# Later spills, earlier x tiles and chunk products by quarters in a fused recurrent and gated block

## The diff under test

The first half's resident tiles of h are spilled after the whole wo stage, in descending order, rather than one by one within it. Tiles 4 and 5 of the second half's x are fetched into the two `xl` buffers as soon as h1 is done. The load of B moves from step 8 to step 14 of the second half's wo stage, chunk 0 of x to behind the first gate tile, and chunk 1 from before chunk 0 to behind the third gate tile; the chunk steps move accordingly, and so does the sum over B. Each quarter of a chunk has a semaphore of its own, and the products wait by quarters. The tables of powers are built in the second half's v stage alone, with their scratch in another place.

```diff
-STARTS = [2, 5, 8, 11, 14, 16, 18, 20]
+STARTS = [3, 6, 9, 12, 14, 16, 19, 21]
...
+def xh_no(s, d):
+
+    if s == 0:
+        return d if d < 8 else None
+    return None if d in (4, 5) else 8 + d if d < 4 else 6 + d
...
-    tA, tB = arF(96, 256), arF(97, 256)
+    tA, tB = arF(136, 256), arF(137, 256)
...
+    def o_tile(s, d):
+
+        if xh_no(s, d) is None:
+            return x0[d] if s == 0 else xl[d % 2]
+        return xh[xh_no(s, d) % 4]
+
+    def spill_sem(s, d):
+
+        if xh_no(s, d) is None:
+            return (spilled_x0, 128) if s == 0 else (spilled_xl[d % 2], 16)
+        return spilled[xh_no(s, d) % 4], 16 * (xh_no(s, d) // 4 + 1)
...
+                    if i == 0 and k % 4 == 0:
+                        E.wait_ge(xc_in[xc_buf[c]][k // 4], 16 * xc_use[c])
...
-                if s == 0 and j == 1:
+                if s == 0 and j == 2:
                     E.wait_ge(rms_dve, 2)
                     b_sums()
...
-                    table_level(e - 4)
                     h2_scale(0, e - 4)
+                if s == 1 and e >= 3:
+                    for t in range(2 * (e - 3), 2 * (e - 2)) if e < 6 else [e]:
+                        table_level(t)
...
-        def xh_load(n):
-
+        def xh_load(s, d):
+
+            n = xh_no(s, d)
+            if n is None:
+                E.wait_ge(h1_rdy, 2 * NK)
+                E.dma_start(out=xl[d % 2], in_=rows_of(xT, d, s)).then_inc(xl_in[d % 2], 16)
+                return
             if n >= 4:
+                prev = [(t, k) for t in range(2) for k in range(NK) if xh_no(t, k) == n - 4][0]
                 E.wait_ge(spilled[n % 4], 16 * (n // 4))
-                E.wait_ge(hsq_rdy, (hsq_no(0, n - 4) if n < 12 else hsq_no(1, n - 12)) + 1)
-            E.dma_start(out=xh[n % 4], in_=rows_of(xT, n if n < 8 else n - 8, 0 if n < 8 else 1)
-                        ).then_inc(xh_in[n % 4], 16)
+                E.wait_ge(hsq_rdy, hsq_no(*prev) + 1)
+            E.dma_start(out=xh[n % 4], in_=rows_of(xT, d, s)).then_inc(xh_in[n % 4], 16)
...
         for s in range(NSUB):
             for d in range(NK):
-                if s == 0 and d < 8:
-                    xh_load(d + 3)
-                elif s == 1 and d + 11 < 24:
-                    xh_load(d + 11)
-                E.wait_ge(p_ev, 64 * s + 32 + 2 * d + 2)
-                if s == 0 and d >= 8:
-                    E.dma_start(out=rows_of(hsp, d, s), in_=x0[d]).then_inc(spilled_x0, 16)
-                else:
-                    E.dma_start(out=rows_of(hsp, d, s), in_=xh[d % 4]).then_inc(spilled[d % 4], 16)
+                if s == 0 and d < 5:
+                    xh_load(0, d + 3)
+                elif s == 0 and d < 8:
+                    xh_load(1, d - 5)
+                elif s == 1 and d < 5:
+                    xh_load(1, [3, 6, 7, 8, 9][d])
+                elif s == 1 and 7 <= d < NK - 3:
+                    xh_load(1, d + 3)
+                if s == 1 or d < 8:
+                    E.wait_ge(p_ev, 64 * s + 32 + 2 * d + 2)
+                    E.dma_start(out=rows_of(hsp, d, s), in_=o_tile(s, d)).then_inc(spill_sem(s, d)[0], 16)
                 if s == 0 and d == 4:
                     to_tokens(1)
                 if s == 0 and d == 9:
                     to_rows(1)
                 if s == 0 and d >= 1 and d + 1 < NK:
                     xl_load(NK + d + 1)
+            if s == 0:
+
+                E.wait_ge(p_ev, 64)
+                for d in range(NK - 1, 7, -1):
+                    E.dma_start(out=rows_of(hsp, d, s), in_=x0[d]).then_inc(spilled_x0, 16)
+                xh_load(1, 4)
+                xh_load(1, 5)
...
             if c == 0:
-                for i in range(4):
-                    E.wait_ge(spilled[i], 16 * 6)
+                for d in range(12, 16):
+                    E.wait_ge(*spill_sem(1, d))
                 E.wait_ge(hsq_rdy, 64)
             elif c == 1:
                 E.wait_ge(h2_rdy, NK)
+                E.wait_ge(hsq_rdy, 64)
+                E.wait_ge(*spill_sem(1, 4))
+                E.wait_ge(*spill_sem(1, 5))
...
-                if used == w_p4(1, 8):
+                if used == w_p4(1, 14):
                     b_load()
-                if used == w_p4(1, 15):
+                if used == w_p5(0, 0):
+                    chunk_load(0)
+                if used == w_p5(0, 2):
                     chunk_load(1)
-                    chunk_load(0)
```

More of the change, by code:

```diff
@@ L181, in build_nc @@
     b_in = sem("b_in")
-    xc_in = [sem("xc_in0"), sem("xc_in1")]
+    xc_in = [[sem("xc_in%d%d" % (b, i)) for i in range(4)] for b in range(2)]
     tm_in = sem("tm_in")
@@ L187, in build_nc @@
     spilled_x0 = sem("spilled_x0")
+    spilled_xl = [sem("spilled_xl0"), sem("spilled_xl1")]
     stored = [sem("stored0"), sem("stored1")]
@@ L265, in u_pair @@
             buf = xc[xc_buf[c]]
-            E.wait_ge(xc_in[xc_buf[c]], 64 * xc_use[c])
             E.wait_ge(u_ev, u_units(c) + (1 if c < NCH else 0) + pr)
@@ L277, in nb_sums @@
             buf = xc[xc_buf[c]]
-            E.wait_ge(xc_in[xc_buf[c]], 64 * xc_use[c])
             E.wait_ge(u_ev, u_units(c))
             for k in range(NK):
+                if k % 4 == 0:
+                    E.wait_ge(xc_in[xc_buf[c]][k // 4], 16 * xc_use[c])
                 E.matmul(ps[6][:, :], ones_bf[:, :], buf[:, k * L:(k + 1) * L], start=k == 0, stop=k == NK - 1)
@@ L734, in vector @@
                     mean_of(1)
-                if s == 0 and d >= 8:
-                    xt = x0[d]
-                else:
-                    n = d if s == 0 else 8 + d
-                    xt = xh[n % 4]
-                    E.wait_ge(xh_in[n % 4], 16 * (n // 4 + 1))
+                xt = o_tile(s, d)
+                n = xh_no(s, d)
+                if s == 1 or n is not None:
+                    if n is None:
+                        E.wait_ge(xl_in[d % 2], 16 * NK + 16)
+                    else:
+                        E.wait_ge(xh_in[n % 4], 16 * (n // 4 + 1))
                     E.tensor_tensor(xt, xt, m_bc[:, c0:c0 + TS], AL.subtract)
@@ L758, in vector @@
                     h2_scale(0, 12 + d)
-                    table_level(12 + d)
                 if s == 1 and d == 4:
@@ L884, in hr_load @@
                 k = NK - 1 - i
-                E.wait_ge(spilled[k % 4], 16 * (k // 4 + 1))
+                E.wait_ge(*spill_sem(0, k))
                 E.wait_ge(h2_rdy, i - 1)
@@ L888, in hr_load @@
             else:
-                E.wait_ge(spilled[i % 4], 16 * ((8 + i) // 4 + 1))
+                E.wait_ge(*spill_sem(1, i))
                 E.wait_ge(h2_rdy, NK + i)
@@ L904, in nb_square @@
             buf = xc[xc_buf[c]]
-            if k == 0:
-                E.wait_ge(xc_in[xc_buf[c]], 64 * xc_use[c])
+            if k % 4 == 0:
+                E.wait_ge(xc_in[xc_buf[c]][k // 4], 16 * xc_use[c])
             if k >= 8:
@@ L958, in scalar @@
                 E.wait_ge(p_ev, 64 * s + 32 + 2 * d + 2)
-                square(hsq_no(s, d), x0[d] if s == 0 and d >= 8 else xh[d % 4])
+                square(hsq_no(s, d), o_tile(s, d))
                 if s == 0 and d >= 1:
@@ L1057, in sync @@
             xl_load(n)
-        for n in range(3):
-            xh_load(n)
+        for d in range(3):
+            xh_load(0, d)
         to_tokens(0)
@@ L1093, in sync @@
         E.wait_ge(u_mm, u_units(2 * NCH))
-        for i in range(4):
-            E.wait_ge(spilled[i], 16 * 6)
-        E.wait_ge(spilled_x0, 16 * 8)
+        for d in range(NK):
+            E.wait_ge(*spill_sem(0, d))
+            E.wait_ge(*spill_sem(1, d))
         for n in range(2):
@@ L1132, in chunk_load @@
                 E.dma_start(out=buf[:, 4 * i:4 * i + 4, :],
-                            in_=src[:, 4 * i:4 * i + 4, cc:cc + L]).then_inc(xc_in[xc_buf[c]], 16)
+                            in_=src[:, 4 * i:4 * i + 4, cc:cc + L]).then_inc(xc_in[xc_buf[c]][i], 16)
         for w in range(64 + 2 * (NWT - 32)):
```

## What the kernel has to compute

```python
xn = layernorm(x)
Bu = xn @ (gamma * B).T                      # complex, 256 states
H[t] = A * H[t-1] + Bu[t]                    # scan over the tokens
s = Re(H) @ C_re - Im(H) @ C_im + D * xn
routed = sigmoid(xn @ w_router + b_router) > 0.5
h1 = rmsnorm(xn, norm1_w)
h = xn + (h1 @ wv + bv) @ wo
h2 = rmsnorm(h, norm2_w)
mlp = (silu(h2 @ w_gate) * (h2 @ w_up)) @ w_down
g = silu(where(routed, h + mlp, xn))
out = x + s * g
```

## Baseline

| | before |
|---|---|
| time, median of 3 runs | 2700.52 us (2687.52 to 2958.54) |
| the profiled execution's time | 2689.94 us |
| its span, slowest core (all cores) | 2688.1 us (2659.3 to 2688.1) |
| TensorE matmul busy | 2561.8 us, 95% |
| VectorE, ScalarE, GpSimd busy | 36%, 15%, 8% |
| the chain that ended last | PE 82%, DMA 14% |
| DMA, mean moved | 118 GB/s |

### Its profile

One profiled execution on the slowest core, in us unless ns is written; L12 is line 12 of the kernel. 1 busy time (PEld: TensorE's weight loads), 2 busy tenths in 40 slices (PEclk: granted clock), 3 DMA queues, 4 the chain that ended last, 5 costly groups with the idle time before them and its releaser, 6 DMA issues.

```text
span 2688.1 us, 30043 instructions; the slowest of 8 cores (2659.3 to 2688.1 us)
## 1 busy us (share of the span) xinstructions
PE 2561.8 (95%) x11692; PEld 1143.2 (43%) x11692; DVE 962.9 (36%) x1497; ACT 392.6 (15%) x538; POOL 202.8 (8%) x373
## 2 busy tenths in 40 slices
PE   5799869996999999999999999999999999999998
PEld 1244324433444444444444444444444444444443
DVE  3545336833444456511114564411000111144444
ACT  2432123202222100000001110000000000000000
POOL 0000000001000001000000000000000000000000
PEclk9899989998999999999999999999999999999999
DMA  8388964899555345544447877754444444467664
GB/s 204 70 145 175 188 160 90 179 188 158 78 87 91 60 77 93 105 79 78 73 85 149 208 192 154 152 96 75 79 79 73 77 79 77 73 135 154 147 144 109
DMA packets 101130, 316.87 MB, mean 118 GB/s; under 512 B 12032, under 2 KB 28672, under 8 KB 100864
## 3 DMA queue, kind: packets, MB, share of 16 engines
q0 software_dynamic: 65424, 195.06, 44.1%
q1 hardware_dynamic: 31392, 107.27, 14.5%
q10 hardware_dynamic: 4176, 12.63, 1.7%
HBM read 476.36 MB, written 33.57 MB: 190 GB/s over the span
## 4 chain that ended last, share of the span: by engine, by line
PE 82%; DMA 14%; DVE 1%; ACT 1%; issue 1%; SPq 0%; DVEq 0%; POOL 0%; ACTq 0%; POOLq 0%
PE ps L432 23%; PE ps L390 21%; PE ps L409 21%; PE ps L328 8%; DMA hspill<-arena 7%; PE ps L271 4%; DMA arena<-xT 4%; PE ps L440 2%; PE ps L307 1%; DMA maskspill<-tm_mask 1%; DMA cmask_sb<-cmask 1%; DMA arena<-wst 1%; PE ps L252 1%; PE ps L281 1%; DVE arena L515 0%
## 5 line engine op out<-in xcount | busy, mean ns | idle before, releaser
L390 PE MATMUL ps<-arena 128*128 128x512 bf16 x2816 | 625.5, 380 | 8.4 <-DMA arena<-wst 4.8
L409 PE MATMUL ps<-arena 128*128 128x512 bf16 x2816 | 623.9, 380 | 0.0
L432 PE MATMUL ps<-arena 128*128 128x512 bf16 x2816 | 618.2, 379 | 0.0
L772 DVE TENSOR_TENSOR arena<-arena,ps 128x512 bf16<-128x512 f32 x176 | 120.5, 687 | 874.6 <-PE ps L409 871.0
L390 PEld LDWEIGHTS ps<-arena 128*128 128x128 bf16 x2816 | 276.1, 98 | 343.6 <-issue 13.6
L409 PEld LDWEIGHTS ps<-arena 128*128 128x128 bf16 x2816 | 276.1, 98 | 332.8 <-issue 3.0
L432 PEld LDWEIGHTS ps<-arena 128*128 128x128 bf16 x2816 | 275.5, 98 | 332.3
L1156 POOL DMA_DIRECT2D arena<-wst x336 | 178.5, 532 | 2325.2 <-PE ps L390 593.2
L980 ACT ACTIVATE arena<-ps 128x512 f32<-128x512 f32 x176 | 104.9, 597 | 1109.2 <-PE ps L390 1109.1
L328 PE MATMUL ps<-arena 128*128 128x512 bf16 x1024 | 234.2, 387 | 24.1 <-ACT arena L878 24.1
L351 PE MATMUL ps<-arena 128*128 128x512 bf16 x1024 | 230.4, 384 | 0.0
(11 more groups left out here) (156 smaller groups left out, 1098.9 us busy)
## 6 DMA issues: line engine op xcount, KB each, us to landing
arena<-wst POOLq DMA_DIRECT2D x336, 512.0 KB, 5.9
arena<-xT SPq DMA_DIRECT2D x104, 512.0 KB, 7.0
hspill<-arena SPq DMA_DIRECT2D x32, 512.0 KB, 10.4
arena<-hspill SPq DMA_DIRECT2D x32, 512.0 KB, 5.0
out<-arena SPq DMA_DIRECT2D x32, 512.0 KB, 3.6
arena<-xNB POOLq DMA_DIRECT2D x16, 512.0 KB, 11.9
arena<-xT POOLq DMA_DIRECT2D x16, 512.0 KB, 10.6
rr_bc<-hspill ACTq DMA_DIRECT2D x16, 512.0 KB, 5.8
```

What stands on the lines that cost most here:

```text
L390: mm = E.matmul(ps[bank][:, :], wg[:, k * 128:(k + 1) * 128], h2_pl[k][:, q * 512:(q + 1) * 512], start=k == 0, stop=k == NK - 1)
L409: mm = E.matmul(ps[bank][:, :], wu[:, k * 128:(k + 1) * 128], h2_pl[k][:, q * 512:(q + 1) * 512], start=k == 0, stop=k == NK - 1)
L432: mm = E.matmul(ps[b0 + q][:, :], wd[:, i * 128:(i + 1) * 128], ff_pl[j][:, q * 512:(q + 1) * 512], start=j == 0, stop=j == FFC - 1)
L772: E.tensor_tensor(ff_pl[j][:, q * 512:(q + 1) * 512], t5[q], ps[2 * gu_pair(s, 2 * j + q) + 1][:, :], AL.mult).then_inc(ff_rdy, 1)
```

## A guess before measuring

TensorE sets the time almost everywhere, but waits for transfers where the change acts. Credits of 15 + 2 + 21 + 3 + 8 = 49 us off the profiled 2690 gave 2641 us, range 2618 to 2668.

## Timing with the edit

Faster: a run takes 1.5% less time than it did.

The changed kernel took 2647.27 us (median of 4 runs, 2643.89 to 2662.14). Its ratio to the kernel before is 0.9852 with a 95% interval of 0.9814 to 0.9889: about 1.5% less, some 40 us. The ratio leaves out one run of the kernel before, 2958.54 us, that fell in a slower state of the chip; its other runs took 2678.64 to 2700.52 us. The profiled execution took 2643.89 us with a span of 2642.3 us on its slowest core (2619.5 to 2642.3 over the cores); TensorE is busy 2554.5 us of it, 97%.

The account below looks back on a forecast made before the run.

Parts of the forecast that it names:

- The larger chance, 0.5: Whole kernel: faster by over 2% was given 0.5, within 2% 0.48, slower by over 2% 0.02.
- First half: Around the first output projection: eight spills leave, crediting 15 of 32.6 us idle, plus an estimated 2 for the clock.
- The reason given: First half: SyncE issues in order; row writes landed 17.49 and an x load 18.70 us after issue, behind spills.
- the two ways offered: First half: SyncE issues in order, with loads behind spills, and the DMA share is 0.89 there.
- a chain of x loads on two buffers would stay: First half: broadcasts still stand ahead of four or five x loads that alternate on two buffers.
- Second half: Around the second output projection: B and chunk 1 leave, two x tiles are there; 21 of 28.1 us, plus 3 for clock.
- The remark that the last tiles still meet B: Second half: the last x tiles still meet B's load, so 21 of 28.1 us idle was credited.
- Chunks: Later waits for three chunks of x: quarters let products start on the first landing; 8 of 10.6 us credited.
- the 5 for the clock: Clock gains credited beside the idle time: 2 us in the first half and 3 in the second.
- The strongest way to the other side: Late spills hold up ScalarE in the second half's first projection and first gate tiles wait for weights: about 2700 us.
- Its other half: Gate start: B with chunk 0, now later, makes the first gate tiles wait for weights; each stage loses its gain.

## Afterwards

### Why the prediction was right, and what it mis-sized

The time came out within the range and on the side that was forecast: 2647.27 us against 2641, ratio 0.9852. The larger chance, 0.5, stood on a gain above 2%, which did not come; the forecast time itself was a gain of 1.8%. The main cause is that transfers were moved out of stretches in which the DMA engines were already busy 0.87 to 1.00 of the time and TensorE waited for them: its waits between the start of the first wo stage and the down stage fell from 55.8 to 24.1 us (mean of the eight cores), and the last product came 37.4 us earlier (middle core). Of B, the two tiles ahead and the first two chunks of x, each undone by itself in the changed kernel, the chunks cost most: with them loaded as early as before, and all else changed, the waits at the gate start rose from 8.4 to 22.9 us and the ratio to the kernel before was 0.9913 (0.9882 to 0.9943); it was 0.9890 with B early and 0.9893 without the tiles ahead, and these two intervals overlap that of the whole change (0.9814 to 0.9889). The mean span of the cores, 2633.7 us with the change, was 2651.9 with the chunks early, 2642.2 with B early and 2639.3 without the tiles ahead.

The terms, as the prediction put them:

- First half, 17 us credited (15 of idle time, 2 for the clock). Measured, in the first wo and second v stages together: 266.6 to 253.7 us, 12.9 less (the medians of the two stages over the cores, added). Moving the spills alone, in the kernel before, gave 11.1 us in the wo stage, neither the v stage nor the second wo stage took it back, and the mean span of the cores fell by 7.7 us, from 2668.6 to 2660.9. The spills landed in the first 30 us of the second v stage, where the DMA share rose from 0.51 to 0.96, and cost nothing: the waits of that stage stayed (8.9 and 8.8 us). The reason given, an x load landing 18.70 us after its issue behind spills, held: with the change the like load took 11.29 us. Of the two ways offered, SyncE's order and the bytes, neither is shown to be the whole: with the spills on another queue but at their old time the waits of the stage fell from 16.9 to 13.9 us, with the spills moved to 8.5, while the middle core's stage got back 5.6 of 11.1 us; the kernel as a whole was no faster (ratio 1.0027, 0.9986 to 1.0068). That a chain of x loads on two buffers would stay was right too: two loads of 6.95 and 6.52 us still end the stage.
- Second half, 24 us credited (21 and 3). Measured: the second wo stage 128.4 to 116.6 us, 11.8 less; the gate start 56.4 to 61.9 us, in which one step of 13.8 us (64 products) is new, so 8.3 less. Together 20.1. All parts of the reason carry: B put back early cost 4.6 us over the two stages, the two x tiles not fetched ahead 7.4 us at the gate start (of which only 2.2 are left at the last product), and the chunks early most of all. What the move of the tables of powers out of the second wo stage adds was not tried by itself. The remark that the last tiles still meet B was right: TensorE waits 11.86 us there on the slowest core.
- Chunks, 8 us credited. Measured: waits 6.1 to 0.6 us (mean of the cores), and the stretch from the first chunk to the down stage 725.1 to 704.2 us, of which 13.8 is the moved step: 7.1 less. With products waiting for whole chunks again the waits returned to 4.2 us; how much of the rest the wider spacing of the late chunks brought was not tried.

The sum is 12.9 + 20.1 + 7.1 = 40.1 for the middle core, against 49 forecast; all three terms came out smaller. The step that was off is their size for a usual core: the idle time was taken from one core, the slowest of one execution, with 32.6 us in the first half, 28.1 in the second and 10.6 at the chunks, 71.3 in all, while the mean core waited 25.8, 23.9 and 6.1, 55.8 in all. The prediction's own shares of the idle time (15 of 32.6, 21 of 28.1, 8 of 10.6), taken of the mean core's waits, give an estimate of 34 us, and 39 with the 5 for the clock. The waits do set which core is slowest: from the first wo stage to the down stage the slowest core before waited 70.6 us and the fastest 45.8, after it was 31.7 and about 14. Held to its own basis, one profiled execution against another, the forecast was 3 us off: 2689.94 to 2643.89 is 46.0 us. That is nearer than the runs as a whole give, and one pair of executions does not decide it.

The strongest way to the other side, the late spills holding up ScalarE in the second half's v stage, was not seen: the mean core waits 8.8 us in that stage after and 8.9 before. Its other half shows in small: on four of the eight cores the largest wait at the gate start is now one for weights, 1.65, 5.96, 0.54 and 2.73 us.

### What to carry to other kernels

Where a stage shows the DMA engines busy above 0.9 and the matrix engine waiting, list every transfer issued in it and ask which has a later deadline; moving those into the next stretch with room gave 1.5% here with the same matmuls, and moving one group of them, the spills, to another queue at the same time gave no faster kernel. A full stretch is not by itself a loss: the one that took the spills went to a DMA share of 0.96 and TensorE was as busy as before, 21.42 of 30 us in place of 21.05. Move them together: a late B with early chunks waited longer at the gate start (22.9 us) than the kernel before did (15.5). Size such a change by the waits of all cores, not by those of the slowest, and hold small differences to the mean of the cores.

### What the runs showed of the hardware

The order of a queue counts where one instruction in it waits for a landing. With the chunks early, chunk 0's wait for the spills stood 28.80 us ahead of the weights on GpSimd's queue, the first weight tile behind it took another 23.22 us to land, and TensorE lost 12.74 us though five weight tiles are buffered; with the change the same wait is 23.59 us long, and TensorE on that core lost nothing to weights. A wait also costs after it has ended: 32 products took 8.80 us behind an idle time of 11.86 us and 7.07 after that, with the granted clock at 0.86 over that stretch of 50 us, between its two levels of 1.2 and 2.4 GHz in the mean.
